# A routed expert loop: ready shared work ahead of the first block, eight weight blocks instead of four, loads ordered by the gathers

**Trace summary.** The page is one execution under the profiler, slowest core; times in us unless marked ns, Lnnn a source line. Parts: engine busy times, 40 slices in busy tenths (PEclk is TensorE's granted clock), DMA queues, the critical chain, the costliest instruction groups (busy, mean ns, idle before and its releaser), DMA issues.

```text
span 234.8 us, 3171 instructions
## 1 busy us (share of the span) xinstructions
PE 185.9 (79%) x1092; PEld 111.0 (47%) x1092; DVE 137.2 (58%) x220; ACT 58.9 (25%) x153; POOL 54.3 (23%) x77
## 2 busy tenths in 40 slices
PE   0399877777677777668898899949999998888863
PEld 0123211111111111111487647739999887787863
DVE  0798888888888888889588869401221112122203
ACT  2000000000000000000286657403555465535201
POOL 6000000000000000002003000475777677334500
PEclk9999999999999999999999999976999999999999
DMA  6899999999999999999200110482677887866053
GB/s 219 334 424 423 421 423 424 420 421 426 421 423 428 420 421 426 423 417 400 105 3 1 45 47 0 119 302 54 198 246 223 245 223 219 272 235 216 26 179 102
DMA packets 13699, 63.23 MB, mean 269 GB/s; under 512 B 2427, under 2 KB 3461, under 8 KB 8941
## 3 DMA queue, kind: packets, MB, share of 16 engines
q1 hardware_dynamic: 10930, 59.23, 65.0%
q0 software_dynamic: 1472, 3.02, 5.1%
q10 hardware_dynamic: 1284, 0.82, 1.1%
HBM read 60.51 MB, written 2.56 MB: 269 GB/s over the span
## 4 chain that ended last, share of the span: by engine, by line
PE 45%; DMA 33%; DVE 12%; ACT 3%; issue 3%; POOL 1%; SPq 0%; ACTq 0%; POOLq 0%; DVEq 0%
DMA ring<-tiles_dram 25%; PE psum L825 13%; PE psum L993 11%; PE psum L1004 7%; DVE ring L276 6%; PE psum L925 4%; DMA rest_tile<-rest_dram 3%; PE psum L933 3%; DMA t_rows<-t_dram,src 2%; ACT g L517 2%; DMA y_in<-y_dram 2%; PE psum L865 2%; PE psum L859 1%; DMA y_dram<-y_rows,dst 1%; PE psum L983 1%
## 5 line engine op out<-in xcount | busy, mean ns | idle before, releaser
L276 DVE TENSOR_TENSOR ring<-ring 128x2048 f32<-128x2048 f32 (+2 forms) x44 | 89.9, 2059 | 13.9 <-DMA ring<-tiles_dram 13.8
L825 PE MATMUL psum<-ring 128*64 128x512 f32 x312 | 78.0, 624 | 23.1 <-DVE ring L276 23.1
L825 PEld LDWEIGHTS psum<-ring 128*64 128x64 f32 x312 | 20.2, 140 | 81.7 <-DVE ring L276 54.2
L517 ACT ACTIVATE g<-psum,block_b 128x128 f32<-128x128 f32 x92 | 26.3, 368 | 36.3 <-PE psum L993 36.3
L993 PE MATMUL psum<-tb,w 128*128 128x128 f32 x184 | 27.0, 293 | 5.0 <-ACT g L517 2.4
L392 POOL DMA_INDIRECT t_rows<-t_dram,src x23 | 23.7, 1032 | 28.1 <-DVE dst L764 21.4
L427 ACT ACTIVATE h_rows<-psum 128x512 f32<-128x512 f32 x1 | 0.6, 597 | 109.3 <-PE psum L825 109.3
L399 POOL DMA_INDIRECT y_dram<-y_rows,dst x23 | 23.0, 1000 | 19.8 <-DVE y_rows L780 18.6
L993 PEld LDWEIGHTS psum<-tb,w 128*128 128x128 f32 x184 | 23.9, 203 | 7.0 <-ACT g L517 3.4
L276 POOL TENSOR_TENSOR ring<-ring 128x512 f32<-128x512 f32 x1 | 1.7, 1727 | 104.1 <-DMA ring<-tiles_dram 104.1
L775 DVE COPY tb<-psum 128x128 f32<-128x128 f32 x23 | 6.7, 292 | 31.5 <-PE psum L983 31.5
(11 more groups left out here) (151 smaller groups left out, 117.0 us busy)
## 6 DMA issues: line engine op xcount, KB each, us to landing
ring<-tiles_dram SPq DMA_DIRECT2D x37, 1120.0 KB, 11.8
w<-experts_dram SPq DMA_DIRECT2D x23, 512.0 KB, 5.0
sw<-experts_dram SPq DMA_DIRECT2D x2, 512.0 KB, 12.1
ring<-tiles_dram SPq DMA_DIRECT2D x3, 256.0 KB, 10.7
ring<-tiles_dram SPq DMA_DIRECT2D x1, 608.0 KB, 10.7
ring<-tiles_dram SPq DMA_DIRECT2D x1, 512.0 KB, 11.6
t_dram<-h_rows SPq DMA_DIRECT2D x2, 256.0 KB, 2.0
y_in<-y_dram SPq DMA_DIRECT2D x2, 256.0 KB, 3.8
```

Source lines behind the costliest of these rows:

```text
L276: return eng.tensor_tensor(w, w, m, ALU.mult)
L517: n = eng.activation(g[:, b % 2, cols], banks[b % 2][:, cols], ACT.Gelu, bias=block_b1[:, fb, b:b + 1])
L825: return eng.matmul(banks[n // 2][el * B:(el + 1) * B, :], tile[0:parts, P:W0], tile[0:parts, c:c + 512], start=start, stop=stop)
```

**Timings so far.**

| what | value |
|---|---|
| timed runs, median | 235.95 us |
| the profiled execution: time, span | 236.56 us, 234.8 us |
| PE busy | 185.9 us (79%) |
| DVE, ACT, POOL busy | 137.2, 58.9, 54.3 us |
| shared up pieces (L925), 32 matmuls of 512 columns | 16.0 us |
| shared down pieces (L933), 128 matmuls of 128 columns | 16.5 us |
| block up (L993), 184 matmuls | 27.0 us |
| block down (L1004), 184 matmuls | 24.5 us |
| gathers (L392), 23 | 23.7 us on POOL, 4.9 us median to landing |
| scatters (L399), 23 | 23.0 us on POOL |
| weight loads (L327), 23 of 512 KB | 5.0 us median to landing |

**Task.**

```python
hs = gelu(einsum('td,nfd->ntf', t, sw1) + sb1)            # 2 shared experts, F = 512
shared = einsum('ntf,ndf->td', hs, sw2) + sb2.sum(axis=0)
probs = softmax(t @ gate_w.T + gate_b)                    # 8 routed experts
top_v, top_i = top_k(probs, 2)
cw = zeros_like(probs).at[arange(T)[:, None], top_i].add(top_v)
hr = gelu(einsum('td,efd->etf', t, rw1) + rb1)
oe = einsum('etf,edf->etd', hr, rw2) + rb2
return shared + einsum('etd,te->td', oe, cw)
```

**Change tried.** Block 0's weights (always the first routed expert's) are loaded as soon as the first half has released the memory; the others follow once the experts are known, and loads 2 to 7 each wait for the gather two blocks before. The ring has eight places. The gathers wait for their source addresses alone, and three small operations of VectorE move behind those addresses. On TensorE the pieces of down(1) and down(2) all stand ahead of or between the first blocks; up(LAST, 0 to 2) stand at blocks 7, 10 and 13, and up(LAST, 3) behind the last block, with the bias and residual matmuls between it and down(LAST).

```diff
-DOWN1_TURN, CW_TURN, DOWN2_TURN, BASE_TURN = (0, 1), (2, 3), (4, 5, 6, 7), 8
-LAST_UP = (9, 11, 13, 15)
+CW_TURN, BASE_TURN = (2, 3), 5
+LAST_UP = (7, 10, 13)
-WRING = 4
+WRING = 8
...
+            eng.wait_ge(h_summed, 2)
+            eng.dma_start(w[:, 0, :], experts[NS]).then_inc(w_loaded[0], 16)
             for q in range(2):
...
-            eng.wait_ge(h_summed, 2)
             eng.wait_ge(experts_known, 1)
-            for b in range(NB):
+            for b in range(1, NB):
                 e = eng.value_load(e_at[0:1, b:b + 1], min_val=NS, max_val=NX - 1)
+                if 2 <= b < WRING:
+                    eng.wait_ge(gathered[b - 2], 16)
                 after(eng, b_down, b - WRING + 1)
...
-            eng.wait_ge(ids_ready, 2)
+            eng.wait_ge(ids_ready, 1)
             for b in range(AHEAD):
                 gather(b)
+            eng.wait_ge(ids_ready, 2)
...
+            last_gelu(FB - 1)
...
-                link(eng.tensor_scalar(e_of[:, :], e_sum[:, :], float(NR - 1), None, ALU.min))
-                eng.tensor_scalar(e_at[:, :], e_of[:, :], float(NS), None, ALU.add).then_inc(experts_known, 1)
-                eng.tensor_scalar(block_e[:, :], e_of[0:NR, :], row_no[0:NR, :], None, ALU.is_equal)\
-                   .then_inc(block_e_ready, 1)
...
                 eng.tensor_scalar(src[:, :], src2[:, :], 1, None, ALU.arith_shift_right).then_inc(ids_ready, 1)
+                link(eng.tensor_scalar(e_of[:, :], e_sum[:, :], float(NR - 1), None, ALU.min))
+                eng.tensor_scalar(e_at[:, :], e_of[:, :], float(NS), None, ALU.add).then_inc(experts_known, 1)
+                eng.tensor_scalar(block_e[:, :], e_of[0:NR, :], row_no[0:NR, :], None, ALU.is_equal)\
+                   .then_inc(block_e_ready, 1)
...
-            down(1, 0)
-            down(1, 1)
-
-            for b in range(-2, NB):
-                if 0 <= b + 1 < NB:
+            for n in range(4):
+                down(1, n)
+
+            t_block(0)
+            down(2, 0)
+            block_up(0)
+            t_block(1)
+            down(2, 1)
+            block_up(1)
+            t_block(2)
+            down(2, 2)
+            block_down(0)
+            block_up(2)
+            t_block(3)
+            down(2, 3)
+            block_down(1)
+            for b in range(2, NB):
+                if b + 1 < NB:
                     block_up(b + 1)
                 if b + 2 < NB:
                     t_block(b + 2)
-                if b in DOWN1_TURN:
-                    down(1, 2 + DOWN1_TURN.index(b))
                 if b in CW_TURN:
                     cw_turned(CW_TURN.index(b))
-                if b in DOWN2_TURN:
-                    down(2, DOWN2_TURN.index(b))
...
-                if b >= 0:
-                    block_down(b)
-
-            for n in range(4):
-                down(LAST, n)
+                block_down(b)
+
+            up(LAST, FB - 1)
             last_biases(1, False)
             for n in range(4):
                 eng.matmul(banks[5][:, n * P:(n + 1) * P], ident[:, :], h2[:, 4 + n, :], start=False, stop=False)
+            for n in range(4):
+                down(LAST, n)
```

**Forecast.** TensorE and GpSimd together were taken to set the end: last scatter near 208.9 instead of 221.90 us, 13.0 gained, the 12.9 behind it unchanged, about 1.3 taken back. Predicted 224.3 us, 8 in 10 between 221.5 and 228.5.

**After the run.** Faster: a run takes 4.9% less time than it did.

The changed kernel takes 223.96 us (median of 4 runs, 223.61 to 224.57), the kernel before 235.78 us in the same comparison: ratio 0.9507, 95% interval 0.9474 to 0.9539. The profiled execution took 224.14 us with a span of 222.3 us.

What follows compares the result with a forecast made beforehand.

Steps and rivals of the forecast that it cites:

- TensorE's two dry stretches end: TensorE's wait from 152.93 to 155.38 us and its late block-loop idling go; last block ends near 209.3 instead of 221.3.
- 455 matmuls of 128 columns at 0.118 us each: TensorE's work left behind 152.93 us: 455 x 0.118 plus 2.7 for three 512-column pieces, 56.4 us.
- GpSimd sets the end together with TensorE: GpSimd's 46 gather and scatter issues take 61.2 us from near 148.7, so the last scatter starts near 208.9.
- the earlier start of the queue: Gather addresses come some 0.9 us earlier, so GpSimd's queue starts near 148.7 us.
- What follows the last scatter is unchanged: From the last scatter's start to the end of the span: 12.9 us, as before.
- 1.3 us taken back for waits that reappear: Allowance of about 1.3 us, as both engines run almost without slack and DMA engines were already 0.79 busy.
- Weight loads crowd the gathers: Rival: eight loads in flight delay each block's rows, 0.6 us more per block, about 237 us; any slowdown given 0.02.
- The 13.0 us of gain: The last scatter starts near 208.9 us instead of 221.90.

**Why the prediction was right, and which step of it missed.**

**TensorE's two dry stretches end: right.** The forecast was that the wait for the first gathered rows (2.45 us and slow matmuls behind it) and the late stalls of the block loop would both go, with the last block done near 209.3 us. It was done near 207.6: TensorE is busy 55.00 of the 55 us from 150 to 205, at the full granted clock. Its term, 455 matmuls of 128 columns at 0.118 us each, was too large: 0.118 was the mean of a stretch that also held 512-column ones, and a group of eight 128-column ones goes in 0.893 us, 0.112 each. That is about 3 us less. The stream began 0.2 us later than forecast and had one wait of 0.49 us; some 0.6 us more was not traced to one place. Together that leaves the 1.7 us.

**GpSimd sets the end together with TensorE: half right.** The forecast put the last scatter at 208.9 us, from 46 issues of 1.33 us; it started at 208.46, 45 issues of 1.32 us behind the first gather at 148.93. The sum held one gap of 0.31 us too many, and the earlier start of the queue, forecast as 0.9 us, was 0.7 (148.93 against 149.62). The two engines did arrive almost together: in the kernel with the new loads and the old order the last scatter started 0.27 us after VectorE's copy of the last results was done (210.71 and 210.98 us), and by that the changed kernel's could have started at 208.34, 0.12 us before it did. But only GpSimd holds it: with three shared pieces moved behind the last block TensorE finished its last block 2.95 us earlier, and the last scatter stood as far behind the first gather as ever (59.49 and 59.53 us).

**What follows the last scatter is unchanged: wrong.** This is the step that failed. It was put at 12.9 us and took 13.8 (208.46 to the end at 222.3), since the scatter landed in 4.29 us instead of 3.08 (the reload behind it gave 0.25 us back). A 16 KB instruction fetch occupied one DMA engine from 1.59 to 3.11 us behind the scatter's start, and the scatter's last 4 KB moved only then. With 1.7 us of needless matmuls ahead of the fetch it came behind the rows, and the scatter landed in 2.29 us.

**1.3 us taken back for waits that reappear: near in size by luck, wrong in place.** TensorE's only wait after 150 us and before its last block's end was 0.49 us, and GpSimd had none. The loss was 0.94 us in what follows the last scatter, which the forecast had as unchanged. The 13.0 us of gain less 1.3 gave 224.3 us; the trace has 13.44 less 0.94, and the time is 223.96.

**Weight loads crowd the gathers: didn't happen.** The median gather lands in 5.2 us instead of 4.9 and the DMA engines are 0.89 busy from 171 to 190 us instead of 0.79, but the rows are gathered nine blocks ahead and no block waited for them.

**The main cause.** It is the way the weights are loaded. With the early load of block 0, the ring of eight and the paced loads, and TensorE's order left as it was, the kernel took 225.72 us, 10.6 us less than the kernel before; the whole change gave 11.8. The ring of eight alone gave 4.2 us (231.0 us; it ended the late stalls, and the interval is 0.4 to 2.2%). The early load and the pacing together gave the other 6.4, or 5.3 by the difference of the two kernels' medians: the first rows were there 3.3 us after their gather's issue instead of 5.7, and the matmuls behind them went at the full granted clock instead of 0.50 (a group of eight took 1.13 us, not 2.04). Which of the two did it was not run apart. The new order of the shared pieces by itself gave 4.0 us (232.35 us). On top of the new loads the order and the earlier addresses together gave only 1.8 (1.2 by the difference of the gains), because both the order and the loads remove the first wait. By the traces those two moved the last scatter 2.5 us earlier (210.98 to 208.46): 0.5 is the earlier start of GpSimd's queue, 2.0 that its last scatters no longer wait for TensorE; and 1.5 were lost again in the slower landing (2.79 to 4.29), which leaves the 1.0 us between the two profiled spans (223.3 and 222.3). The earlier addresses had no run of their own. The prediction gave the first wait to the shared pieces; it would have ended for the loads' sake alone.

**What to carry to other kernels.**

When two parts of a change each remove the same wait, run them apart before crediting either: here 10.6 and 4.0 us make 11.8 together. Loads for later blocks that start together with the small gather that everything waits for can delay it: here the first rows took 5.7 us with such loads and at most 3.3 with one load ahead and the others behind the gathers. When an engine's queue shows the same short idle time before each of its instructions, multiply: 46 issues of 1.32 us were the floor here, and with 2.6 us of TensorE's work moved out of the way they took the same 59.5 us.

**What the runs showed of the hardware.**

An instruction fetch can lengthen the end of a kernel. The packet records of the traces give, for each kernel that was run, the one 16 KB fetch nearest the last scatter (all times are us behind that scatter's start):

| kernel | fetch | scatter's last 4 KB through | scatter landed |
|---|---|---|---|
| the changed kernel | 1.59 to 3.11 | 3.55 | 4.29 |
| before, with the new order of the shared pieces | 1.72 to 2.59 | 3.03 | 3.78 |
| the kernel before | 0.75 to 1.90 | 2.43 | 3.08 |
| before, with the early load, the ring of eight and the pacing | 0.73 to 1.61 | 2.15 | 2.79 |
| before, with the ring of eight | 0.67 to 1.55 | 2.09 | 2.72 |
| changed, without the pacing | 1.80 to 2.68 | 1.89 | 2.26 |
| changed, all up(LAST) pieces behind the last block | 1.94 to 2.97 | 1.89 | 2.26 |
| changed, with 1.7 us of needless matmuls behind the last block | 3.46 to 4.34 | 1.89 | 2.29 |

The first data packet of a scatter starts about 1.55 us after the issue. Where the fetch begins in time to be ahead of one engine's 4 KB share, that share moves when the fetch is over, and the landing grows by up to 2.0 us. Where it began at 1.80 or later (three kernels), the last 4 KB were through at 1.89 and the landing took 2.26 to 2.29 us. The Trainium skill, "Runtime: NRT & Kernel Launch", section "Instruction fetch mechanics", says that the instructions are refilled in 16 KiB blocks over a DMA queue of the sequencer's own, and calls the cost "mostly hidden". The block size agrees with the records of queue 8 (16384 bytes each); the large ones on a second queue, 14, have 8192. In this case the cost isn't hidden: the scatter that met a fetch took up to 2.0 us longer to land. The Trainium skill, "DMA: Bandwidth & Descriptors", section "SWDGE vs HWDGE vs iDMA", says that a DMA engine takes turns between its queues and changes over only between packets. That the scatter's share starts just as the fetch ends agrees (3.10 and 3.11 in the changed kernel, 2.59 and 2.59 with the new order alone); in the three kernels with earlier fetches it starts 0.02 to 0.17 us behind the fetch's end. That both were on the same DMA engine is argued from this, as the records don't name the engine.

The five executions without the pacing spread over 2.8 us (222.6 to 225.43), and the profiled one is the fastest, with the fetch at 1.80, just too late to do harm. That the slower ones met it was not traced. Nor is it shown which engine's instructions are fetched: the needless matmuls of TensorE (1.72 us) moved the record by 1.73 us, which points to TensorE.
